# The query-value fold of an attention block: from POOL products and DVE sums to TensorE, with other orders

## What was changed

Wqv is loaded in its natural layout, four 128 x 128 blocks of rows, and bqv as four columns of `cols`, no longer broadcast to all partitions. POOL scales a 128 x 4 block matrix with Ws and multiplies it with bqv (`qv_weigh`); PE contracts both (`qv_fold`, five matmuls); ACT takes the results to `wv` and `bias_v` (`qv_take`). `qv_prod`, `qv_sum`, `qv_bias` are gone. All five orders are different, in the whole kernel; only the beginnings are shown.

```diff
-    add(("qv_prod",), "POOL", [("load_mirror",), ("load_sums",)])
-    for k in range(2):
-        add(("qv_sum", k), "DVE", [("qv_prod",)])
-    add(("qv_bias",), "POOL", [("qv_sum", 1)])
+    add(("qv_weigh",), "POOL", [("load_cols",)])
+    add(("qv_fold",), "PE", [("qv_weigh",), ("load_sums",)], "one", ("qv_take",))
+    add(("qv_take",), "ACT", [("qv_fold",), ("load_mirror",)])
...
-    add(("v_tok",), "DVE", [("v_proj",), ("qv_bias",)])
+    add(("v_tok",), "DVE", [("v_proj",)])
...
-            "load_sums": [(wqv_tmp, t["WqvT"]), (bqv_tmp, t["bqv"].partition_broadcast(P))],
+            "load_sums": [(wqv_tmp, t["Wqv"].rearrange("(c p) n -> p c n", p=P))],
...
+                    elif kind == "qv_fold":
+                        pe.wait_ge(*upto("qv_weigh"))
+                        pe.wait_ge(s_fills, 2)
+                        pe.wait_ge(*upto("load_sums"))
+                        for c in range(4):
+                            mm(z[:, 4 * c:4 * c + 4], wqv_tmp[:, c, :], wblock[:, :])
+                        m = mm(z[:, H:2 * H], ones[:, :], bblock[:, :, :].rearrange("p c i -> p (c i)"))
...
+                        A(wv[:, RAWC:RAWC + H], bank("qv_fold")[:, 0:H], ACT.Copy).then_inc(sem(name), 1)
+                        m = A(bias_v[:, RAWC:RAWC + H], bank("qv_fold")[:, H:2 * H], ACT.Identity, bias=bs[:, 0:1])
...
+                    elif kind == "qv_weigh":
+                        pool.wait_ge(*upto("load_cols"))
+                        pool.tensor_scalar(wblock[:, :], cols[:, BLOCK_COL:BLOCK_COL + 4], cols[:, WS_COL:WS_COL + 1],
+                                           float(QK) ** -0.5, ALU.mult, ALU.mult).then_inc(sem(name), 1)
+                        pool.wait_ge(*upto(*name, short=1))
+                        m = TT(bblock[:, :, :], wblock[:, :].unsqueeze(1).broadcast_to([P, 4, 4]),
+                               cols[:, BQV_COL:BQV_COL + 4].unsqueeze(2).broadcast_to([P, 4, 4]), ALU.mult)
...
 PE
-        x_turn.0+4@0 x_turn.1+2@1 proj.0+3@0 proj.1@1 spread.1.0+10@0 spread.1.1@1 spread.0.0@2 spread.0.1@3 max.1.0@01
-        spread.2.0@4 max.0.0@23 spread.3.0@5 max.1.1@01 spread.2.1@6 max.0.1@23 gturn.0.0@5 spread.3.1@4 max.2.0+3@01 st.1.0@45
-        max.3.0@23 v_proj@6 st.0.0@45 max.0.2@01 gturn.0.1+1@2 gturn.1.0@3 max.2.1@45 max.3.1@01 st.2.0@23 pv.0.0@6 max.6.0@45
+        x_turn.1+4@0 x_turn.0+2@1 proj.0+3@0 proj.1@1 qv_fold@2 spread.0.0+3@3 spread.1.0@0 spread.1.1@1 spread.2.0@4
+        spread.0.1@5 max.1.0@01 spread.2.1@3 max.0.0@45 spread.3.0@6 max.2.0@01 spread.3.1@3 max.1.1@45 gturn.0.0@2 max.3.0@01
+        st.0.0@23 v_proj@6 max.0.1@45 max.3.1@01 st.1.0@23 pv.0.0@6 gturn.1.0@4 max.4.0@23 st.2.0+1@01 max.5.0@45 pv.1.0@6
...
 DVE
-        ln1_stats.0 ln1_stats.1 weigh ln1_norm.0 ln1_norm.1 squares rem.0 rem.1 low.0 low.1 mirror lay_q.1 lay_q.0 mir_dot
-        rowmax.1.0 rowmax.0.0 qv_sum.0 qv_sum.1 rowmax.1.1 rowmax.0.1 rowmax.2.0 rowmax.3.0 rowmax.0.2 v_tok rowmax.2.1
-        rowmax.3.1 rowmax.6.0 rowmax.7.0 rowmax.5.0 rowmax.4.0 rowmax.1.2 rowmax.4.1 rowmax.5.1 rowmax.6.1 tables.0.0 rowmax.7.1
+        ln1_stats.1 ln1_stats.0 weigh ln1_norm.1 ln1_norm.0 squares rem.0 rem.1 low.0 low.1 mirror lay_q.1 lay_q.0 mir_dot
+        rowmax.1.0 rowmax.0.0 rowmax.2.0 rowmax.1.1 rowmax.3.0 v_tok rowmax.0.1 rowmax.3.1 rowmax.4.0 rowmax.5.0 rowmax.7.0
+        rowmax.2.1 rowmax.0.2 rowmax.6.0 rowmax.1.2 out_fold rowmax.7.1 rowmax.6.1 rowmax.4.1 rowmax.5.1 rowmax.1.3 rden.0
...
 POOL
-        ln1_rstd.0 ln1_rstd.1 root clear mir_prod qv_prod gsplit.0.0 wipe mir_sub gsplit.0.1 gsplit.1.0 qv_bias gsplit.3.0
+        ln1_rstd.1 ln1_rstd.0 root qv_weigh clear wipe mir_prod mir_sub gsplit.0.0 gsplit.1.0 gsplit.0.1 gsplit.2.0 gsplit.1.1
...
 SP
-        x_load load_wqk load_spread.0 load_mirror load_values load_sums load_spread.1 load_search spill.0 spill.1 stack.0.3
-        stack.1.2 stack.1.3 stack.0.2 load_layers.0.0 load_layers.0.1 load_layers.0.2 load_layers.0.3 load_layers.0.4
+        x_load load_wqk load_spread.0 load_mirror load_values load_sums load_spread.1 load_search spill.0 spill.1 stack.0.2
+        stack.1.2 stack.0.3 stack.1.3 load_layers.0.0 load_layers.0.1 load_layers.0.2 load_layers.0.3 load_layers.0.4
```

More of the change, by code:

```diff
@@ L74 @@
[L74 to L97, removed]
@@ new lines @@
+        st.0.0@23 v_proj@6 max.0.1@45 max.3.1@01 st.1.0@23 pv.0.0@6 gturn.1.0@4 max.4.0@23 st.2.0+1@01 max.5.0@45 pv.1.0@6
+        max.7.0@23 max.2.1@01 st.3.0@45 pv.2.0@6 gturn.2.0@2 max.0.2@45 max.6.0+1@01 st.5.0@23 pv.3.0@6 max.1.2@45 st.4.0@23
+        gturn.0.1@6 out_turn@0 pv.5.0@1 gturn.3.0@4 gturn.0.2@5 gturn.1.1@6 max.7.1@23 max.6.1@01 out_back@4 st.6.0@67 pv.4.0@5
+        st.0.1@23 st.7.0@67 max.4.1@45 pv.6.0@0 max.5.1@23 st.1.1@45 max.1.3@67 pv.7.0@1 gturn.3.1@2 gturn.2.1@3 st.2.1@45
@@ new lines @@
+        max.7.2@01 max.3.2@67 pv.1.1@2 st.4.1@45 max.2.2@01 pv.0.1@3 st.3.1@67 max.0.3@45 pv.2.1@2 st.5.1@01 max.5.2@67
+        max.4.2@45 pv.4.1@3 pv.3.1@0 st.7.1@67 st.6.1@23 max.6.2@45 gturn.1.2@1 pv.5.1@0 st.0.2@67 max.5.3@45 max.2.3@23
+        pv.6.1@0 st.1.2@67 max.4.3@45 pv.7.1@1 att_turn.0@0 gturn.2.2@6 gturn.3.2@7 gturn.0.3@1 wf.0@0 st.2.2@45 max.3.3@23
+        pv.0.2@6 st.3.2@01 pv.1.2@7 pv.2.2@6 st.5.2@45 st.4.2@23 n2_turn.0@7 pv.3.2@0 pv.5.2@1 st.6.2@23 max.7.3@45 att_turn.1@0
+        m1.0.1@1 m1.0.0@6 pv.4.2@7 wf.1@6 m2.0@0 st.7.2@45 max.6.3@67 st.0.3@23 pv.6.2@1 pv.7.2@0 st.1.3@67 n2_turn.1@1
@@ new lines @@
+        h_turn.0.0@2 gturn.3.3@3 gturn.1.3@0 gturn.2.3@4 m1.1.1@5 m1.1.0@1 qk.0.0.1@2 qk.0.0.0@3 m2.1@5 st.2.3@01 pv.0.3@4
+        pv.1.3@5 st.3.3@01 st.4.3@67 pv.2.3@2 pv.3.3@4 st.5.3@67 pv.4.3@5 h_turn.0.1@3 st.6.3@01 st.7.3@67 att_turn.2@5
+        qk.0.1.0@2 wf.2@3 pv.5.3@5 pv.7.3@3 pv.6.3@0 qkT.0.0.0@1 qkT.0.0.1@4 n2_turn.2@5 qk.0.1.1@0 m1.2.0@1 m1.2.1@5 s.0.0@23
+        v.0.0@1 m2.2@4 v.0.1@5 pT.0.0.0@4 qkT.0.1.0@1 att_turn.3@2 pT.0.0.1@4 wf.3@0 h_turn.0.2@3 o.0.0.0@2 o.0.0.1@0 qk.0.2.1@3
@@ new lines @@
+        n2_turn.3@2 qk.0.2.0@1 m1.3.0@0 m1.3.1@2 qkT.0.1.1@4 oT.0.0@5 m2.3@0 s.0.1@67 wo.0.0@2 v.0.2@0 h_turn.0.3@1 shift.0.0@2
+        pT.0.1.1@4 qk.0.3.0@1 qk.0.3.1@5 pT.0.1.0@4 qkT.0.2.0@3 n_turn.0.0@2 o.0.1.1@6 o.0.1.0@4 mg.0.0.2@2 qkT.0.2.1@7
+        mg.0.0.1@3 mg.0.0.0@0 oT.0.1@6 s.0.2@45 v.0.3@7 ma.0.0.0@0 ma.0.0.1@2 ma.0.0.2@3 wo.0.1@6 qkT.0.3.1@1 mlp2.0.0@0
+        pT.0.2.1@3 qkT.0.3.0@2 shift.0.1@6 h_turn.1.0@1 pT.0.2.0@0 s.0.3@45 o.0.2.0@0 o.0.2.1@7 qk.1.0.1@1 qk.1.0.0@7 oT.0.2@0
@@ new lines @@
+        pT.0.3.1@6 n_turn.0.1@4 pT.0.3.0@5 wo.0.2@0 o.0.3.1@6 o.0.3.0@5 mg.0.1.0@4 shift.0.2@1 mg.0.1.2@0 mg.0.1.1@6 oT.0.3@5
+        v.1.0@2 qkT.1.0.1@3 ma.0.1.1@6 ma.0.1.0@0 ma.0.1.2@4 n_turn.0.2@1 wo.0.3@5 mg.0.2.0@4 mlp2.0.1@6 mg.0.2.2@7 mg.0.2.1@5
+        shift.0.3@4 h_turn.1.1@3 ma.0.2.2@6 ma.0.2.0@7 ma.0.2.1@5 qkT.1.0.0@1 qk.1.1.0@0 mlp2.0.2@5 n_turn.0.3@1 s.1.0@67
+        h_turn.1.2@1 mg.0.3.2@4 mg.0.3.0@5 mg.0.3.1@3 qk.1.1.1@2 ma.0.3.0@0 ma.0.3.2@1 qk.1.2.1@3 ma.0.3.1@4 qk.1.2.0@5
+        qkT.1.1.0@0 mlp2.0.3@4 v.1.1@1 pT.1.0.0@2 h_turn.1.3@4 pT.1.0.1@6 qkT.1.1.1@0 qk.1.3.0@4 qk.1.3.1@3 s.1.1@67 o.1.0.1@0
@@ new lines @@
+        o.1.0.0@2 qkT.1.2.1@5 v.1.2@1 pT.1.1.1@2 qkT.1.2.0@5 oT.1.0@0 pT.1.1.0@6 s.1.2@45 o.1.1.1@2 o.1.1.0@0 qkT.1.3.0@1
+        v.1.3@3 wo.1.0@7 pT.1.2.0@2 qkT.1.3.1@0 shift.1.0@4 oT.1.1@5 pT.1.2.1@1 s.1.3@67 o.1.2.0@2 o.1.2.1@5 n_turn.1.0@4
+        wo.1.1@3 pT.1.3.0@2 oT.1.2@5 shift.1.1@3 pT.1.3.1@6 mg.1.0.0@4 mg.1.0.2@2 o.1.3.0@7 o.1.3.1@6 wo.1.2@5 oT.1.3@7
+        mg.1.0.1@6 shift.1.2@4 n_turn.1.1@5 ma.1.0.0@3 wo.1.3@2 mg.1.1.1@5 mg.1.1.2@3 mg.1.1.0@7 shift.1.3@2 ma.1.0.2@6
+        n_turn.1.2@5 ma.1.1.1@7 ma.1.0.1@3 ma.1.1.0@4 ma.1.1.2@0 mg.1.2.0@6 mg.1.2.1@1 mlp2.1.0@3 mg.1.2.2@0 n_turn.1.3@1
@@ L101 @@
+        ma.1.2.1@2 mlp2.1.1@7 mg.1.3.2@1 mg.1.3.0@6 ma.1.2.0@0 mg.1.3.1@7 ma.1.2.2@3 ma.1.3.2@2 ma.1.3.0@6 ma.1.3.1@7 mlp2.1.2@3
+        mlp2.1.3@2
     """,
     "ACT": """
-        load_ident load_cols warm x_feat.0 x_feat.1 hi.0 hi.1 mid.0 mid.1 lay_k.1 lay_k.0 lay_q_end.3 lay_q_end.2 lay_k.2
-        lay_k.3 gcopy.0.0 probs.1.0 probs.0.0 gcopy.0.1 gcopy.1.0 probs.2.0 raw.0.0 probs.3.0 raw.2.0 raw.1.0 gcopy.3.0 raw.3.0
-        gcopy.2.0 probs.5.0 gcopy.0.2 gcopy.1.1 probs.4.0 raw.5.0 gcopy.2.1 probs.6.0 raw.4.0 probs.7.0 probs.1.1 raw.6.0
@@ L106 @@
[L106 to L123, removed]
+        load_cols load_ident warm x_feat.1 x_feat.0 hi.0 hi.1 mid.0 mid.1 lay_k.1 lay_q_end.2 lay_k.0 lay_k.2 qv_take
@@ new lines @@
+        lay_q_end.3 lay_k.3 gcopy.0.0 probs.0.0 probs.1.0 gcopy.1.0 raw.0.0 probs.2.0 raw.1.0 probs.3.0 gcopy.2.0 raw.2.0
+        probs.5.0 raw.3.0 gcopy.0.1 probs.4.0 raw.5.0 gcopy.3.0 gcopy.1.1 gcopy.0.2 out_copy probs.6.0 raw.4.0 probs.0.1
+        probs.7.0 probs.1.1 raw.6.0 raw.7.0 gcopy.3.1 gcopy.2.1 probs.2.1 probs.4.1 raw.1.1 lexp.0 raw.0.1 probs.3.1 probs.5.1
+        raw.2.1 raw.4.1 raw.3.1 probs.7.1 probs.6.1 raw.5.1 probs.0.2 gcopy.1.2 raw.6.1 probs.1.2 raw.7.1 att_feat.0 gcopy.2.2
@@ new lines @@
```

(52 more changed lines are left out.)

74 lines of the change are left out of this document (25 added, 49 removed).

## The program it belongs to

```python
# per batch element x: [512, 128]
xn    = _ln(x, g1, b1)
q, k  = _lin(xn, Wq, bq) / sqrt(8), _lin(xn, Wk, bk)            # 16 heads of 8
score = softmax(q @ k.T)                                        # per head, 512 x 512
v     = _lin(xn, Wv, bv).reshape(n, R=8, HD=8)
out   = einsum('bhij,bjrd->bihrd', score, v)
qv    = _lin(xn, Wqv, bqv).reshape(n, H=16, 1, QK=32) / sqrt(32)
comp  = softmax(concat([broadcast(qv), out], -1) @ Ws.T + bs, axis=3)   # over r
out   = (comp * out).sum(axis=3)
x     = x + _lin(out, Wf, bf); x = x + ffn(_ln(x)); x = _layernorm(...)
# then two layers of windowed attention (8 heads of 64) and a gated MLP, and a last layernorm
```

## Baseline

| | |
|---|---|
| time, median of 3 runs | 189.13 us (188.95 to 189.44) |
| the profiled execution: time, span | 188.75 us, 186.9 us (slowest core; the others from 185.3) |
| busy PE, DVE, ACT, POOL | 174.7, 149.8, 132.0, 108.7 us |
| granted TensorE clock, by core | 0.988 to 0.998 |
| chain that ended last, by engine | PE 49%, POOL 17%, DVE 14%, DMA 7%, issue 6% |

### One profiled run, no edit

The page is one execution under the profiler, slowest core; times in us unless marked ns, Lnnn a source line. Parts: engine busy times, 40 slices in busy tenths (PEclk is TensorE's granted clock), DMA queues, the critical chain, the costliest instruction groups (busy, mean ns, idle before and its releaser), DMA issues.

```text
span 186.9 us, 6603 instructions; the slowest of 8 cores (185.3 to 186.9 us)
## 1 busy us (share of the span) xinstructions
PE 174.7 (93%) x2528; PEld 131.4 (70%) x2528; DVE 149.8 (80%) x348; ACT 132.0 (71%) x304; POOL 108.7 (58%) x196
## 2 busy tenths in 40 slices
...
GB/s 113 111 303 247 140 120 72 126 5 299 34 62 69 250 56 25 7 0 23 43 0 40 23 0 21 52 0 34 0 62 2 0 4 59 60 33 0 4 2 56
DMA packets 9195, 11.94 MB, mean 64 GB/s; under 512 B 1566, under 2 KB 6216, under 8 KB 9164
## 3 DMA queue, kind: packets, MB, share of 16 engines
...
## 4 chain that ended last, share of the span: by engine, by line
PE 49%; POOL 17%; DVE 14%; DMA 7%; issue 6%; SPq 2%; ACT 2%; POOLq 0%; DVEq 0%
PE pair L646 40%; PE pair L649 9%; DVE work L1002 4%; POOL rn L1252 4%; DMA parts_scratch<-shared 3%; POOL rstd L1252 2%; DVE gm L1117 2%; DMA k_stack<-parts_scratch 2%; DMA x_in<-in_x 2%; POOL rn L1379 2%; SPq L1436 2%; POOL work L1252 2%; DVE ss L1161 2%; POOL logit L1252 1%; POOL raw L1252 1%
## 5 line engine op out<-in xcount | busy, mean ns | idle before, releaser
L1117 DVE TENSOR_REDUCE gm<-pair 128x2 f32<-128x1024 f32 x32 | 37.6, 1216 | 2.8 <-PE pair L646 2.8
L858 ACT ACTIVATE probs<-pair 128x1024 f32<-128x1024 f32 x32 | 32.5, 1024 | 7.9 <-PE pair L646 7.6
L646 PE MATMUL pair<-vt,probs 128*64 128x65 f32 x1024 | 35.1, 224 | 0.0
L646 PEld LDWEIGHTS pair<-vt,probs 128*64 128x64 f32 x1024 | 31.9, 138 | 4.5 <-issue 1.9
L1252 POOL TENSOR_TENSOR rn<-rn,neg_half 128x8 f32<-128x8 f32 x16 | 26.8, 1676 | 1.3
L646 PE MATMUL pair<-wqkv,h_t 128*128 128x512 f32 x48 | 25.4, 621 | 0.0
L858 ACT ACTIVATE wexp<-pair,wm 128x128 f32<-128x128 f32 x64 | 18.1, 378 | 5.3 <-DVE wm L1182 5.2
L1002 DVE TENSOR_TENSOR work<-pair,rot 128x512 f32<-128x512 f32 x32 | 21.1, 679 | 0.1
L1252 POOL TENSOR_TENSOR work<-work,rn 128x512 f32<-128x512 f32 x16 | 16.6, 1042 | 3.9 <-DVE work L1002 2.6
L646 PE MATMUL pair<-rest_k,w 128*114 128x128 f32 (+1 forms) x96 | 14.2, 275 | 0.0
L646 PEld LDWEIGHTS pair<-rest_k,w 128*114 128x114 f32 (+1 forms) x96 | 12.1, 178 | 2.1 <-issue 1.6
...
## 6 DMA issues: line engine op xcount, KB each, us to landing
...
```

The lines of the kernel that those rows point to most:

```text
L646: return pe.matmul(b_out, lhsT, rhs, start=start, stop=stop, skip_group_check=True)
L858: return act.activation(dst, src, fn, **kw)
L1117: m = dve.tensor_reduce(gm[:, i % STEP_BUFFERS, s % 2, :], bank("max", s, k), AX, ALU.max, negate=True)
```

## A guess before measuring

DVE was taken to bound 14 to 36 us, TensorE close behind. DVE gives 1.4 us, TensorE's 1.26 us of gaps limit it, later stages return a few tenths: about 1.2 us less, 187.9 us, range 186.3 to 189.5 us.

## Timing with the edit

The kernel now needs 0.56% less time.

| | before | after |
|---|---|---|
| time, median of 20 runs each on one chip | 189.30 us | 188.81 us |
| ratio after to before | | 0.9944 [0.992, 0.9967] |
| the profiled execution: time, span | 188.75 us, 186.9 us | 190.77 us, 188.9 us |
| busy PE, DVE, ACT, POOL | 174.7, 149.8, 132.0, 108.7 us | 176.0, 149.4, 132.6, 104.6 us |
| chain that ended last: PE, POOL, DVE | 49%, 17%, 14% | 60%, 8%, 15% |

The ratio is worth 1.06 us of 189.3. The medians are of all 20 runs, every ratio here is of the fast runs alone, and the profiled execution of after is a slow one, in which core 6 fell behind (spans: 183.7 to 186.1 us, and 188.9 us on core 6).

The account below looks back on a forecast made before the run.

Parts of the forecast that it names:

- From 14 to 36 us DVE sets the pace, and work that TensorE starts earlier moves the whole rest forward.: 14 to 36 us: DVE busy 21.55 of 22 us, almost all row maxima; TensorE work started earlier moves the rest forward.
- DVE gives 1.4 us.: 14 to 36 us: taking the two sums, 0.69 + 0.68 us, off DVE wins 1.4 us.
- The five matmuls fit into the heat wait, at most 1.4 us.: Five added fp32 matmuls on TensorE take at most 1.4 us, in a wait that heat matmuls filled before.
- The token values come about 3 us earlier.: Token values, ready at 26.2 us before, come about three us earlier, so first value products fill TensorE's gaps.
- The stacks should be used somewhat earlier.: Stacks for slots 4 to 7, asked for in another order, should be used somewhat earlier; no size given.
- Later stages give back a few tenths.: Later stages, whose orders are shuffled as well, should lose a few tenths of a us of the gain.
- A slower time, if the new orders make a wait in the later stages where the chain passes POOL and DVE.: Later stages: a new wait, or a longer clock drop, costs 2 us: 189.9 us; slower by over 0.3%, chance 0.20.
- 187.9 us, about 1.2 us less.: Whole kernel: forecast time 187.9 us, about 1.2 us less; faster by over 0.3%, chance 0.62.

Follow-up runs that it names:

- the early part alone: New fold and orders of after up to about 44 us, orders of before from there on, against the kernel before: ratio 1.0281 [1.0241, 1.032].
- the late part alone: Old fold and orders of before up to about 44 us, orders of after from there on, against the kernel before: ratio 0.9982 [0.9958, 1.0006].

## Review

### Why the time came out as forecast, by another way than forecast

The main cause: the new orders of DVE took away a lock-out at 81 us, a time in which POOL is held up while DVE works. In the kernel before, POOL sets the pace from 78 to 93 us, and one of its small operations, a maximum on 8 elements that takes 0.25 us at the median, took 1.99 us on every core behind four DVE operations in a row that read both inputs from SBUF. After the change it took 0.24 us on every core. The Trainium skill, page "SBUF — State Buffer", section "Who interferes with whom", says that a DVE instruction with two SBUF inputs contends with a GpSimd instruction that reads SBUF, and that the one that comes second waits the other out. The traces agree for POOL, with 1.99 us behind four such instructions and 0.24 to 0.25 us beside a reduction. They differ in two points, and there the traces decide: POOL waited out all four and not only the one that it met, and in the kernel with the one move told below, a DVE sum with two SBUF inputs that began 0.22 us after a POOL operation of 1.66 us was not held up (0.68 us, as elsewhere).

Moving one rotary sum (one of those four DVE operations) two places up in DVE's order, in the kernel before and with nothing else changed, took 0.9857 [0.9833, 0.9881] of the time; the whole change took 0.9944 [0.992, 0.9967]. From the start of that maximum to the first tile's residual `yb`, the addition behind the attention of the first windowed layer at 105 to 107 us, the kernel before takes 26.27 us on mean over the cores, the whole change 24.74 and the one move 23.90. The new orders thus win 1.53 us there. They don't win all that the one move wins, because POOL and DVE hold each other up anew at 99 us: a POOL operation takes 1.00 instead of 0.57 us and a DVE operation 1.06 instead of 0.34, on all eight cores.

- *From 14 to 36 us DVE sets the pace, and work that TensorE starts earlier moves the whole rest forward.* DVE was busy 21.55 of 22 us there, which is right, though row maxima were 17.7 us of it and not almost all. But a busy share is not a path. The operands of slots 4 to 7 (the stacks) go to DRAM and back, and the chain of waits passes them up to 28.29 us on the slowest core of the kernel before, and on all eight cores after the change. With the sums gone, DVE was busy 19.90 us and had as many row maxima done as before, or fewer: the tenth started at 29.50 instead of 28.72 us.
- *DVE gives 1.4 us.* This is the step that failed. The sums left DVE as forecast (0.69 + 0.68 us), and it brought nothing: the fold alone with the orders of before took 0.9994 [0.9971, 1.0017], and the new orders took 0.9948 [0.9928, 0.9969] with the old fold against 0.9944 [0.992, 0.9967] with the new. On the cores looked at, with the orders of before 0.66 us of it turned at once into a wait for POOL; with the new orders DVE waited 1.37 us for the stacks.
- *The five matmuls fit into the heat wait, at most 1.4 us.* They took 1.03 + 0.37 us. The size was right. That the wait could take them without harm was not so everywhere: with fewer heat matmuls and the old orders TensorE waited 1.65 us for Wqv, three of eight cores fell to 1.2 GHz, and the time was 1.0056 [1.0022, 1.0089].
- *The token values come about 3 us earlier.* They came 2.6 us earlier on the cores compared (23.12 instead of 25.73 us) and 2.1 us on mean over all eight (23.39 instead of 25.50), without an effect on the end that the runs show. *The stacks should be used somewhat earlier.* They were: the first matmul on one started at 25.22 instead of 28.29 us, on the same two cores. But at 29 us DVE stood still for another of them.
- *Later stages give back a few tenths.* The sign was wrong: they are where the gain is. The first tile's residual `yb` came 2.06 us earlier on mean over the cores (107.44 to 105.38) with the one move, and 0.76 us earlier (107.44 to 106.68) with the whole change.
- *A slower time, if the new orders make a wait in the later stages where the chain passes POOL and DVE.* Part of this came: the hold-up at 99 us costs 1.15 us on every core. It was outweighed at 81 us. That it costs the end as much is read from the traces; no run takes it away alone.
- *187.9 us, about 1.2 us less.* The ratio is worth 1.06 us. The number held by luck, because a gain that was not seen stood in for one that did not come.

Ahead of 81 us the whole change loses: it comes to POOL's maximum 0.77 us later on mean over the cores, and 0.23 us later without core 6. On that core of the profiled execution TensorE stops for 2.18 us at 35 us within a value product, with nothing in the profile that releases it, and then runs at 1.2 GHz until 43.7 us:

```profile
33.86 1.04 PE L647 MATMUL pair<-vt,probs 128*64 128x65 f32 x28
37.08 0.49 PE L647 MATMUL pair<-vt,probs 128*64 128x65 f32 x4 [2.18 <-issue]
```

What remains open: the price of the new early orders by themselves, since cutting the orders in two at 44 us added losses at the seam (1.0281 with the early part alone, 0.9982 with the late part alone), what the hold-up at 99 us is worth at the end, and why TensorE stops at 35 us.
